# Cross-attention on eight cores: the mask's load in SyncE's queue, zeroing matmuls placed anew, and a new order of the work on TensorE, ScalarE and VectorE

## The chip, the cores and the metric

The kernel runs on all 8 cores of one Trainium2 chip, as one launch. Cores 0 to 3 are one die, cores 4 to 7 the other. The metric is the device time of the slowest core in microseconds (us). Each core has five engines with queues of their own: TensorE (PE; PEld are its weight loads), VectorE (DVE), ScalarE (ACT), GpSimd (POOL) and SyncE (SP), which here only issues transfers.

## The reference

```python
q = x @ Wq + bq;  k = ctx @ Wk + bk;  v = ctx @ Wv + bv      # x (4,512,512), ctx (4,64,512)
# 32 query heads of 16, 8 key/value heads of 16, 4 query heads share one key/value head
scores = einsum('bkgld,bksd->bkgls', q, k) / sqrt(16) + mask  # mask (4,1,512,64)
out = einsum('bkgls,bksd->bkgld', softmax(scores), v)
y = out.reshape(4,512,512) @ Wo + bo + x
return (y - mean(y)) * rsqrt(var(y) + 1e-6) * gamma + beta
```

Everything is float32.

## The kernel before

**Tiling.** Each core has 256 rows of x, which are one half of a batch, and that batch's 64 context rows. No core talks to another. The 256 rows are two tiles of 128 (t = 0, 1). The 512 columns of heads are four groups of 128 (c = 0 to 3); a group is 8 query heads, handled as two quads (q = 0, 1).

**Stages on TensorE, in the order of its program.** Six zeroing matmuls open PSUM banks (`ps_y` twice, `ps_s` four times). `spread_mask` (L257) spreads the mask over the partitions; it waits for the mask's load. `keys` (L241) waits for `ctx_wk` and makes the keys; VectorE adds their bias (`kt`, L577); `repeat_keys` (L250) copies them into place and VectorE makes `k_blk` (L518). `queries(c)` (L293) is a group's projection, eight matmuls, which may be issued as two halves of four by k; ScalarE adds the bias (`add_queries`, L430). `values` (L266) and `turn_values` (L274) make the values, with ScalarE between them (`vt_rep`, L484) and behind them (`v_blk`, L435). `scores(c)` (L305) adds scores onto the mask that ScalarE has put in the bank (`place_mask`, L460). VectorE takes the maximum (`peaks`, L527, and `max_parts`, L556 to L562), `shift(c)` (L317) subtracts it, and ScalarE takes the exponential (`exps`, L441). `outputs(c)` (L340) multiplies by the values, VectorE divides by the sums (L542, L547), `turn_outputs(c)` (L349) transposes, ScalarE and VectorE split the result into a high and a low part (`o_high` L450, `o_low` L567), and `project(c)` multiplies by Wo in three passes (L366, L367, L368), for c = 3 in one (L362). Wo itself is split into high parts by ScalarE (`wo_high`, L464) and low parts by GpSimd (`wo_low`, L639). `place(t)` (L445) puts x + bo into the output bank. VectorE ends with the layer norm of tile 0, then of tile 1 (L603 to L620).

**What sets the order.** Each engine's list of calls is written out by hand and runs in that order; waits between engines are semaphores. A stage that stands behind a waiting one on the same engine waits too. `keep_busy(n, bank)` issues n zeroing matmuls (L371) that compute nothing that is used. They go to bank `ps_y[:, 0]` while it holds nothing yet.

**Transfers.** SyncE issues all loads but the mask's, in a fixed order: `ctx_wk` (keys' weights, context and constants), `wq_x_top` (first group of Wq, half of x), `x_low`, Wq's group 1, `wv`, Wq's groups 2 and 3, then what the end needs. ScalarE issues the mask's load as its first instruction. The mask is 64 KB on 32 partitions.

Of the kernel before, what the change touches and what calls it, by code (L numbers as in the profile page):

```python
# [29 lines left out]
NT = T // P  # L30
# [4 lines left out]
HALF = S // 2  # L35
# [18 lines left out]
def cross_attention(nc, mask_s, wq_x_top, x_low, ctx_wk, wv, wq, wo, x_n, bo, gamma_beta, out):  # L54
    with ExitStack() as ctx:
# [9 lines left out]
        mask_s_sb = sb("mask_s_sb", [P, 2 * T])  # L65
# [6 lines left out]
        wv_sb = sb("wv_sb", [P, NK, P])  # L72
# [43 lines left out]
        ps_y = ps("ps_y", [P, NT, D])  # L116
# [6 lines left out]
        wv_in = sem("wv_in")  # L123
# [82 lines left out]

        @block.sync
        def _(sp):
            sp.dma_start(ctx_wk_raw[:], ctx_wk).then_inc(ctx_in, 16)
            sp.dma_start(wq_x_top_sb[:], wq_x_top).then_inc(x_top_in, 16)  # L210
            sp.dma_start(x_low_sb[:], x_low).then_inc(x_low_in, 16)
            sp.dma_start(wq_sb[:, 0], wq[0]).then_inc(wq_in[0], 16)
            sp.dma_start(wv_sb[:], wv).then_inc(wv_in, 16)
            for c in range(2, NC):
                sp.dma_start(wq_sb[:, c - 1], wq[c - 1]).then_inc(wq_in[c - 1], 16)
            sp.dma_start(res[:], x_n).then_inc(res_in, 16)
            sp.dma_start(bo_sb[:], bo.rearrange("(o n) -> o n", o=1).broadcast_to([P, D])).then_inc(bo_in, 16)
            for h in range(2):
                cs = slice(h * NC // 2, (h + 1) * NC // 2)
                sp.dma_start(wo_raw[:, cs, :], wo[:, cs, :]).then_inc(wo_in[h], 16)  # L220
            sp.dma_start(gamma_beta_sb[:], gamma_beta.rearrange("(o v) n -> o v n", o=1).broadcast_to([P, 2, D])).then_inc(gamma_beta_in, 16)

            sp.wait_ge(y_ready, 1)
            sp.dma_start(out[0], y[:, 0, :]).then_inc(stored[0], 16)
            for p in range(2):
                cols = slice(p * D // 2, (p + 1) * D // 2)
                sp.wait_ge(y_ready, 2 + p)
                sp.dma_start(out[1, :, cols], y[:, 1, cols]).then_inc(stored[1 + p], 16)
            for n in range(3):
                sp.wait_ge(stored[n], 16)  # L230

        @block.tensor
        def _(pe):
# [43 lines left out]
            def queries(c, ks=range(NK)):  # L277
                if c == 0:
                    pe.wait_ge(mask_kept, 1)
                    pe.wait_ge(x_top_in, 16)  # L280
                else:
                    pe.wait_ge(wq_in[c - 1], 16)
                weights = wq_first if c == 0 else wq_sb[:, c - 1]
                if c == 2:

                    pe.wait_ge(queries_added, 1)
                if c == 3:

                    pe.wait_ge(v_ready, GRP)
                for k in ks:  # L290
                    if c == 0 and k == NK // 2:
                        pe.wait_ge(x_low_in, 16)
                    last = mm(query_bank(c)[:, 0:T], weights[:, k, :], x_rows(k), start=k == 0 and c != 1, stop=k == NK - 1,  # L293
                              skip_group_check=True)
                if k == NK - 1:
                    last.then_inc(queries_done, 1)
# [77 lines left out]
            def keep_busy(n, bank):  # L374
                for _ in range(n):
                    zero_bank(bank)
# [5 lines left out]
                for q in range(QPC):  # L382
                    zero_bank(ps_s[:, c, q, :]).then_inc(s_opened, 1)
            spread_mask()
            keep_busy(1, ps_y[:, 0, :])
            keys()
            keep_busy(1, ps_y[:, 0, :])
            repeat_keys()
            keep_busy(1, ps_y[:, 0, :])
            queries(0)  # L390
            queries(1, (0, 1))
            scores(0)
            queries(1, (2, 3))
            values()
            queries(2, (0, 1))
            turn_values()
            scores(1)
            shift(0)
            queries(2, (2, 3))
# [1 line left out]
            shift(1)  # L401
            scores(2)
            outputs(0)
            scores(3)
            shift(2)
            outputs(1)
            turn_outputs(0)
            outputs(2)
            shift(3)
            project(0)  # L410
            turn_outputs(1)
            turn_outputs(2)
            for t in range(NT):
                outputs(3, tiles=(t,))
            project(1, (0,))
            turn_outputs(3, (0,))
            project(2, (0,))
            project(3, (0,))
# [5 lines left out]
        @block.scalar  # L424
        def _(act):
            go = nc.scalar.activation

            def add_queries(c):
                act.wait_ge(queries_done, c + 1)
                go(queries_t[:, c, :], query_bank(c)[:, 0:T], ACT.Identity, bias=early_sb[:, E_BQ + c:E_BQ + c + 1]).then_inc(queries_added, 1)  # L430

            def value_blocks():
                act.wait_ge(v_done, 1)
                for g in range(GRP):
                    go(v_blk[:, :, :, g, 0:HD].rearrange("p k h d -> p h k d"), ps_o[:, 0:2 * P].rearrange("p (h k d) -> p h k d", h=2, k=KVH),  # L435
                       ACT.Copy, scale=early_sb[:, E_VHEAD + g:E_VHEAD + g + 1]).then_inc(v_ready, 1)

            def exps(c):
                for q in range(QPC):
                    act.wait_ge(shifted, QPC * c + q + 1)  # L440
                    go(probs[:, c, q].rearrange("p h n -> p (h n)"), ps_s[:, c % 2, q, :], ACT.Exp).then_inc(exp_done, 1)  # L441

            def place(t):
                act.wait_ge(res_ready, t + 1)
                go(ps_y[:, t, :], res[:, t, :], ACT.Copy).then_inc(placed, 1)  # L445

            def o_high(c):
                act.wait_ge(o_t_done, NT * (c + 1))
                bank, _ = output_place(c, 0)
                go(o_hi[:, c, :], bank[:, 0:T], ACT.Copy).then_inc(o_hi_done, 1)  # L450

            def last_o(t):
                act.wait_ge(o_t_done, NT * (NC - 1) + t + 1)
                go(o_last[:, t * P:(t + 1) * P], turned_place(NC - 1, t), ACT.Copy).then_inc(o_last_done, 1)

            def place_mask(c):
                for q in range(QPC):
                    if c >= 2:
                        act.wait_ge(exp_done, QPC * (c - 2) + q + 1)
                    go(ps_s[:, c % 2, q, :], mask_sb[:], ACT.Copy).then_inc(mask_placed, 1)  # L460

            def wo_high(c):
                act.wait_ge(wo_in[c * 2 // NC], 16)
                go(wo_hi[:, c, :], wo_raw[:, c, :], ACT.Copy).then_inc(wo_hi_ready, 1)  # L464


            act.dma_start(mask_s_sb[0:HALF, :], mask_s).then_inc(mask_in, 16)
            act.wait_ge(eps_set, 1)
            go(table[:], eps[:], ACT.Exp)
            act.wait_ge(mask_spread, 1)  # L470
            go(mask_sb[:], ps_w[:], ACT.Copy).then_inc(mask_kept, 1)
            act.wait_ge(s_opened, 2 * QPC)
            act.wait_ge(mask_kept, 1)
            place_mask(0)
            place_mask(1)
            act.wait_ge(ctx_in, 16)
            for q in range(QPC):
                go(neg_pick[:, q, :].rearrange("p (g s) -> p g s", g=GRP),
                   early_sb[:, E_VHEAD:E_VHEAD + GRP].rearrange("p (g s) -> p g s", s=1).broadcast_to([P, GRP, HALF]),
                   ACT.Copy, scale=early_sb[:, E_NEG + q:E_NEG + q + 1]).then_inc(neg_pick_ready, 1)  # L480

            add_queries(0)
            act.wait_ge(vt_done, 1)
            go(vt_rep[:].rearrange("p h (g s) -> p h g s", g=GRP),  # L484
               ps_o[:, 0:S].rearrange("p (h o s) -> p h o s", h=2, o=1).broadcast_to([P, 2, GRP, HALF]),
               ACT.Identity, bias=early_sb[:, E_BV:E_BV + 1]).then_inc(vt_repeated, 1)
            add_queries(1)
            value_blocks()
            exps(0)
            place_mask(2)  # L490
            add_queries(2)
            add_queries(3)
            exps(1)
            place_mask(3)
            wo_high(0)
            act.wait_ge(y_opened, NT)
            place(0)
            exps(2)
            o_high(0)

            act.wait_ge(k_ready, NC)
            place(1)
            wo_high(1)
            wo_high(2)
            exps(3)
            o_high(1)
            o_high(2)
            for t in range(NT):
                last_o(t)

        @block.vector
        def _(dve):
# [78 lines left out]
            for c in range(1, NC - 1):  # L591
                invert_sums(c)
                divide(c)
            o_low(1)
            o_low(2)
            for t in range(NT):
                tile = slice(t, t + 1)
                invert_sums(3, tile)
                divide(3, tile)

            def measure(t):
                dve.wait_ge(y_done, t + 1)
# [133 lines left out]
```

## Time and profile before

| | us |
|---|---|
| median of 3 runs | 43.77 (43.72 to 43.79) |
| profiled execution, its own time | 44.19 |
| its span, on the slowest core (core 0) | 42.5 |
| spans of cores 1 to 7 | 41.0, 40.0, 41.9, 39.8, 41.2, 40.9, 41.3 |
| TensorE busy on core 0 | 33.6 |
| VectorE, ScalarE, GpSimd busy on core 0 | 21.3, 18.8, 9.4 |

The span runs from a core's first to its last instruction; the execution's own time is 1.7 us more than the longest span. Busy time of matmuls is modelled and says little by itself. What orders the work is read from the chain of work that ended last and from the order in time.

### The profile page before, as it was taken

How to read it: one execution, taken by the hardware profiler on the slowest of the kernel's cores; microseconds unless marked ns; L12 is line 12 of the kernel's file. 1: busy time of each engine (PE TensorE's matmuls, PEld its weight loads, DVE VectorE, ACT ScalarE, POOL GpSimd, SP SyncE). 2: the span in 40 equal slices, each digit the busy share in tenths (PEclk: the TensorE clock that was granted, in tenths of full speed). 3: DMA queues.
4: the chain of work that ended last, by engine and by line, in shares of the span. 5: the costliest groups of instructions: out<-in, count | busy, mean ns of one | idle time of the engine just before them, and what ended most of it. 6: DMA issues, size and time to landing. Idle time of an engine off the chain costs nothing.

```text
span 42.5 us, 788 instructions; the slowest of 8 cores (39.8 to 42.5 us)
## 1 busy us (share of the span) xinstructions
PE 33.6 (79%) x291; PEld 22.4 (53%) x291; DVE 21.3 (50%) x59; ACT 18.8 (44%) x40; POOL 9.4 (22%) x16
## 2 busy tenths in 40 slices
PE   1994830999999999999999988999999999900000
PEld 1220300858886668758846844797788748100000
DVE  1870000024900399069602989999439119998800
ACT  0850069940022007699979964589860201000000
POOL 2570000200000000000199208304990000505000
PEclk9999999555999999999999999999999999999995
DMA  0079959998998996982000000000000000006061
GB/s 0 6 123 362 254 212 265 257 228 324 374 378 174 185 152 224 417 359 96 0 0 15 0 0 0 0 15 0 0 0 8 0 0 0 0 0 247 0 214 33
DMA packets 2211, 5.23 MB, mean 123 GB/s; under 512 B 256, under 2 KB 512, under 8 KB 2208
## 3 DMA queue, kind: packets, MB, share of 16 engines
q1 hardware_dynamic: 2160, 5.12, 41.6%
q10 hardware_dynamic: 48, 0.07, 1.0%
q8 instruction: 2, 0.03, 0.3%
q14 instruction: 1, 0.01, 0.1%
HBM read 4.66 MB, written 0.52 MB: 122 GB/s over the span
## 4 chain that ended last, share of the span: by engine, by line
PE 59%; DVE 16%; DMA 15%; issue 1%; DVEq 1%
DMA ctx_wk_raw<-ctx_wk 15%; PE ps_w L293 9%; PE ps_s L305 8%; PE ps_s L317 5%; PE ps_y L293 5%; PE ps_o L293 4%; PE ps_s L340 4%; DVE stats L603 3%; DVE centred L612 3%; DVE half_max L527 3%; DVE y L620 3%; PE ps_y L250 3%; PE ps_y L366 3%; PE ps_o L241 3%; PE ps_w L340 3%; PE ps_y L371 3%
## 5 line engine op out<-in xcount | busy, mean ns | idle before, releaser
L527 DVE TRANSPOSE_TENSOR_REDUCE half_max<-ps_s 128x16 f32<-128x512 f32 x8 | 5.2, 694 | 6.5 <-PE ps_s L305 6.5
L653 POOL TENSOR_TENSOR res<-res,bo_sb 128x512 f32<-128x512 f32 x2 | 2.5, 1266 | 13.5 <-DVE max_rows L562 13.5
L639 POOL TENSOR_TENSOR wo_lo<-wo_raw,wo_hi 128x512 fp32r<-128x512 f32 x3 | 3.8, 1277 | 4.4 <-ACT wo_hi L464 2.4
L441 ACT ACTIVATE probs<-ps_s 128x512 f32<-128x512 f32 x8 | 4.3, 597 | 0.9 <-PE ps_s L317 0.9
L305 PE MATMUL ps_s<-queries_t,k_blk 64*128 64x256 f32 x32 | 4.5, 401 | 0.0
L460 ACT ACTIVATE ps_s<-mask_sb 128x512 f32<-128x512 f32 x8 | 4.4, 604 | 0.1
L305 PEld LDWEIGHTS ps_s<-queries_t,k_blk 64*128 64x128 f32 x32 | 2.8, 186 | 1.2 <-issue 1.1
L371 PE MATMUL ps_y<-zeros 128*128 128x512 bf16 x5 | 2.6, 567 | 0.9 <-POOL zeros L641 0.9
L577 DVE TENSOR_SCALAR kt<-ps_o,ctx_wk_raw 128x64 f32<-128x64 f32 x1 | 0.3, 284 | 5.4 <-PE ps_o L241 5.4
L366 PE MATMUL ps_y<-wo_hi,o_hi 128*128 128x512 f32 x6 | 2.8, 463 | 0.0
L317 PE MATMUL ps_s<-max_rows,neg_pick 128*128 128x512 bf16 x8 | 2.4, 384 | 0.3 <-DVE max_rows L562 0.3
L430 ACT ACTIVATE queries_t<-ps_w,ctx_wk_raw 128x256 f32<-128x256 f32 x2 | 1.0, 488 | 3.5 <-PE ps_w L293 3.5
L671 POOL TENSOR_TENSOR rstd<-var_eps,neg_half 128x1 f32<-128x1 f32 x2 | 1.1, 560 | 6.2 <-DVE var_eps L609 6.2
L241 PE MATMUL ps_o<-ctx_wk_raw 128*64 128x64 f32 x16 | 1.1, 321 | 1.6 <-DMA ctx_wk_raw<-ctx_wk 1.6
L367 PE MATMUL ps_y<-wo_lo,o_hi 128*128 128x512 f32 x6 | 2.4, 398 | 0.0
L368 PE MATMUL ps_y<-wo_hi,o_lo 128*128 128x512 f32 x6 | 2.4, 392 | 0.0
L603 DVE BATCH_NORM_STATS2 stats<-ps_y 128x6 f32<-128x512 f32 x2 | 1.4, 696 | 1.8 <-PE ps_y L362 1.8
L241 PEld LDWEIGHTS ps_o<-ctx_wk_raw 128*64 128x64 f32 x16 | 0.9, 221 | 2.3 <-DMA ctx_wk_raw<-ctx_wk 2.3
L518 DVE TENSOR_TENSOR k_blk<-ps_y,ctx_wk_raw 128x256 f32<-128x256 f32 x4 | 1.4, 417 | 1.3 <-PE ps_y L250 1.3
L362 PE MATMUL ps_y<-wo_raw,o_last 128*128 128x512 f32 x4 | 2.0, 591 | 0.0
L371 PE MATMUL ps_s<-zeros 128*128 128x512 bf16 x4 | 1.9, 635 | 0.0
L484 ACT ACTIVATE vt_rep<-ps_o,ctx_wk_raw 128x256 f32<-128x256 f32 x1 | 0.5, 473 | 3.1 <-PE ps_o L266 3.1
(88 smaller groups left out, 63.6 us busy)
## 6 DMA issues: line engine op xcount, KB each, us to landing
wo_raw<-wo SPq DMA_DIRECT2D x2, 512.0 KB, 12.4
wq_sb<-wq SPq DMA_DIRECT2D x3, 256.0 KB, 8.8
wq_x_top_sb<-wq_x_top SPq DMA_DIRECT2D x1, 512.0 KB, 7.3
res<-x_n SPq DMA_DIRECT2D x1, 512.0 KB, 9.6
gamma_beta_sb<-gamma_beta SPq DMA_DIRECT2D x1, 512.0 KB, 13.1
ctx_wk_raw<-ctx_wk SPq DMA_DIRECT2D x1, 392.0 KB, 6.5
x_low_sb<-x_low SPq DMA_DIRECT2D x1, 256.0 KB, 7.5
wv_sb<-wv SPq DMA_DIRECT2D x1, 256.0 KB, 8.6
```

What stands on the lines that cost most here:

```text
L241: last = mm(ps_o[side, 0:S], ctx_wk_sb[:, k, S + side.start:S + side.stop], ctx_wk_sb[:, k, 0:S], start=k == 0, stop=k == NK - 1)
L293: last = mm(query_bank(c)[:, 0:T], weights[:, k, :], x_rows(k), start=k == 0 and c != 1, stop=k == NK - 1, skip_group_check=True)
L305: last = mm(ps_s[:, c % 2, q, half * T:(half + 1) * T], k_blk[r, c, half, :], queries_t[r, c, :], start=False, stop=half == 1, skip_group_ ...
L317: mm(ps_s[:, c % 2, q, :].rearrange("p (h n) -> p h n", h=2), neg_pick[:, q, :], rows, start=False, stop=True, skip_group_check=True).then ...
L340: last = mm(bank[side, at:at + GRP * VW], probs[:, c, q, half, t * P + side.start:t * P + side.stop], v_blk[:, QPC * c + q, half].rearrang ...
L366: mm(ps_y[:, t, :], oh, wo_hi[:, c, :], start=False, stop=False, skip_group_check=True)
L371: return mm(bank, zeros[:, 0:1].broadcast_to([P, P]), zeros[:, 0:1].broadcast_to([P, D]), start=True, stop=True, skip_group_check=True)
L441: go(probs[:, c, q].rearrange("p h n -> p (h n)"), ps_s[:, c % 2, q, :], ACT.Exp).then_inc(exp_done, 1)
L460: go(ps_s[:, c % 2, q, :], mask_sb[:], ACT.Copy).then_inc(mask_placed, 1)
L527: v.tensor_reduce(half_max[:, q], ps_s[:, c % 2, q, :].rearrange("p (h n r) -> p h n r", h=2, r=BLK), AX.X, ALU.max, apply_transpose=True) ...
L603: v.bn_stats(stats[:, t, :], ps_y[:, t, :]).then_inc(stats_done, 1)
L639: gp.tensor_tensor(wo_lo[:, c, :], wo_raw[:, c, :], wo_hi[:, c, :].bitcast(F32), ALU.subtract).then_inc(wo_lo_ready, 1)
```

## The change

The mask's load goes from ScalarE's queue to the head of SyncE's, ahead of `ctx_wk`. `wv` is loaded ahead of Wq's group 1. Three zeroing matmuls stand behind the mask's spread where one stood, and the one ahead of `queries(0)` is gone. The values are computed ahead of `scores(0)` and `queries(1)` is whole behind it. Later, `outputs(1)`, `project(0)` and `outputs(3)` are issued in two parts with other stages between them. ScalarE splits Wo in other places, and VectorE serves tile 0 of group 3 ahead of `o_low(2)`.

```diff
 @block.sync
+            sp.dma_start(mask_s_sb[0:HALF, :], mask_s).then_inc(mask_in, 16)
             sp.dma_start(ctx_wk_raw[:], ctx_wk).then_inc(ctx_in, 16)
             sp.dma_start(wq_x_top_sb[:], wq_x_top).then_inc(x_top_in, 16)
             sp.dma_start(x_low_sb[:], x_low).then_inc(x_low_in, 16)
+            sp.dma_start(wv_sb[:], wv).then_inc(wv_in, 16)
             sp.dma_start(wq_sb[:, 0], wq[0]).then_inc(wq_in[0], 16)
-            sp.dma_start(wv_sb[:], wv).then_inc(wv_in, 16)
...
 @block.tensor
             spread_mask()
-            keep_busy(1, ps_y[:, 0, :])
+            keep_busy(3, ps_y[:, 0, :])
             keys()
             keep_busy(1, ps_y[:, 0, :])
             repeat_keys()
-            keep_busy(1, ps_y[:, 0, :])
             queries(0)
-            queries(1, (0, 1))
+            values()
             scores(0)
-            queries(1, (2, 3))
-            values()
+            queries(1)
+            turn_values()
             queries(2, (0, 1))
-            turn_values()
             scores(1)
...
             outputs(0)
+            outputs(1, (0,))
             scores(3)
             shift(2)
-            outputs(1)
+            outputs(1, (1,))
             turn_outputs(0)
             outputs(2)
             shift(3)
-            project(0)
+            project(0, (0,))
             turn_outputs(1)
+            project(0, (1,))
             turn_outputs(2)
-            for t in range(NT):
-                outputs(3, tiles=(t,))
+            outputs(3, tiles=(0,))
             project(1, (0,))
+            outputs(3, tiles=(1,))
             turn_outputs(3, (0,))
...
 @block.scalar
-            act.dma_start(mask_s_sb[0:HALF, :], mask_s).then_inc(mask_in, 16)
...
-            wo_high(0)
             act.wait_ge(y_opened, NT)
             place(0)
+            wo_high(0)
             exps(2)
+            wo_high(1)
             o_high(0)
+            wo_high(2)
...
             place(1)
-            wo_high(1)
-            wo_high(2)
             exps(3)
...
 @block.vector
             o_low(1)
+            invert_sums(3, slice(0, 1))
+            divide(3, slice(0, 1))
             o_low(2)
-            for t in range(NT):
-                tile = slice(t, t + 1)
-                invert_sums(3, tile)
-                divide(3, tile)
+            invert_sums(3, slice(1, 2))
+            divide(3, slice(1, 2))
```

TensorE's program from the mask's spread to `scores(1)`. The names are PSUM banks on the left of the arrow and operands on the right. Before:

```order
L257 MATMUL ps_w<-mask_s_sb,mask_pick 128x512
L371 MATMUL ps_y<-zeros 128x512
L241 MATMUL ps_o<-ctx_wk_raw 64x64 x8
L371 MATMUL ps_y<-zeros 128x512
L250 MATMUL ps_y<-kt,pick 64x64 x8
L371 MATMUL ps_y<-zeros 128x512
L293 MATMUL ps_w<-wq_x_top_sb 128x256 x2
L293 MATMUL ps_w<-x_low_sb,wq_x_top_sb 128x256 x2
L293 MATMUL ps_y<-wq_x_top_sb,wq_sb 128x256 x2
L305 MATMUL ps_s<-queries_t,k_blk 128x256 x4
L293 MATMUL ps_y<-x_low_sb,wq_sb 128x256 x2
L266 MATMUL ps_o<-ctx_wk_raw,wv_sb 64x64 x8
```

The same place of the changed kernel, in which every line number from SyncE's list on is one higher:

```order
L258 MATMUL ps_w<-mask_s_sb,mask_pick 128x512
L372 MATMUL ps_y<-zeros 128x512 x3
L242 MATMUL ps_o<-ctx_wk_raw 64x64 x8
L372 MATMUL ps_y<-zeros 128x512
L251 MATMUL ps_y<-kt,pick 64x64 x8
L294 MATMUL ps_w<-wq_x_top_sb 128x256 x2
L294 MATMUL ps_w<-x_low_sb,wq_x_top_sb 128x256 x2
L267 MATMUL ps_o<-ctx_wk_raw,wv_sb 64x64 x8
L306 MATMUL ps_s<-queries_t,k_blk 128x256 x4
L294 MATMUL ps_y<-wq_x_top_sb,wq_sb 128x256 x2
L294 MATMUL ps_y<-x_low_sb,wq_sb 128x256 x2
```

Two zeroing matmuls moved ahead of the keys or were added there, one ahead of the queries is gone, and the values stand ahead of the first scores, so that the scores no longer cut `queries(1)` in two.

TensorE's program near its end, from `shift(3)`'s projection of group 0 to the first tile's last transpose. `turn_outputs` is L349, `outputs(3)` the L340 rows. Before:

```order
L367 MATMUL ps_y<-wo_lo,o_hi 128x512
L368 MATMUL ps_y<-wo_hi,o_lo 128x512
L349 MATMUL ps_w<-ident,o_norm 128x128 x2
L349 MATMUL ps_s<-ident,o_norm 128x128 x2
L340 MATMUL ps_o<-v_blk,probs 64x68 x8
L340 MATMUL ps_s<-v_blk,probs 64x68 x8
L366 MATMUL ps_y<-wo_hi,o_hi 128x512
L367 MATMUL ps_y<-wo_lo,o_hi 128x512
L368 MATMUL ps_y<-wo_hi,o_lo 128x512
L349 MATMUL ps_o<-ident,o_norm 128x128
```

And in the changed kernel:

```order
L350 MATMUL ps_w<-ident,o_norm 128x128 x2
L367 MATMUL ps_y<-wo_hi,o_hi 128x512
L368 MATMUL ps_y<-wo_lo,o_hi 128x512
L369 MATMUL ps_y<-wo_hi,o_lo 128x512
L350 MATMUL ps_s<-ident,o_norm 128x128 x2
L341 MATMUL ps_o<-v_blk,probs 64x68 x8
L367 MATMUL ps_y<-wo_hi,o_hi 128x512
L368 MATMUL ps_y<-wo_lo,o_hi 128x512
L369 MATMUL ps_y<-wo_hi,o_lo 128x512
L341 MATMUL ps_s<-v_blk,probs 64x68 x8
L350 MATMUL ps_o<-ident,o_norm 128x128
```

The number of matmuls is the same; the projection of group 1's first tile now stands between the two tiles of `outputs(3)`.

## Rows read from the trace of the kernel before

**Rows 1.** Spans of cores, with the mean granted TensorE clock.
```profile
core 0: 42.5 us, clock 0.948
core 1: 41.0 us, clock 0.980
...
core 3: 41.9 us, clock 0.979
core 4: 39.8 us, clock 0.998
```

**Rows 2.** Core 0's chain that ended last, head: start, duration, what.
```profile
0.80 6.51 DMA ctx_wk_raw<-ctx_wk
...
7.35 1.12 PE ps_o L241 x16
...
10.15 0.54 PE ps_y L371
10.69 1.80 PE ps_w L293 x8
```

**Rows 3.** Core 0 in order of time: start, duration, work [idle before].
```profile
4.39 1.13 PE L257 MATMUL ps_w<-mask_s_sb,mask_pick 128*128 128x512 f32 x2 [0.70 <-DMA mask_s_sb<-mask_s]
...
5.35 0.38 PE L371 MATMUL ps_y<-zeros 128*128 128x512 bf16 x1
```

**Rows 4.** Core 0 by stretch: busy per engine, then granted clock, DMA share, GB/s.
```profile
10.00:10.60 0.60, 0.60 (x6) 0.43 (x3) 0.41 (x2) 0.00 (x0) 0.00 (x0) 0.50 1.06 410
...
10.70:11.00 0.30, 0.30 (x2) 0.28 (x2) 0.30 (x2) 0.00 (x0) 0.00 (x0) 0.98 1.39 444
```

**Rows 5.** Core 3 in order of time, mask's spread and what waits for `ctx_wk`.
```profile
4.92 2.08 PE L257 MATMUL ps_w<-mask_s_sb,mask_pick 128*128 128x512 f32 x2 [1.23 <-DMA mask_s_sb<-mask_s]
...
6.46 0.29 POOL L649 COPY v_blk<-ctx_wk_raw 128x64 f32<-128x64 f32 x1 [3.52 <-DMA ctx_wk_raw<-ctx_wk]
```

**Rows 6.** Core 4's chain that ended last, the same stages.
```profile
3.69 2.00 PE ps_w L257 x2
...
5.91 0.64 PE ps_o L241 x16
...
7.76 0.32 PE ps_y L371
8.08 1.73 PE ps_w L293 x8
```

**Rows 7.** Core 0 in order of time: SyncE's second issue, the first being at 0.80.
```profile
1.23 0.42 SPq L210 DMA_DIRECT2D wq_x_top_sb<-wq_x_top  x1
```

**Rows 8.** Core 0's chain from `scores(0)` to `queries(2)`.
```profile
12.49 0.86 PE ps_y L293 x4
13.35 1.06 PE ps_s L305 x8
...
15.48 0.61 PE ps_o L266 x16
16.09 1.06 PE ps_w L293 x4
```

**Rows 9.** Core 0's waits (total, times, longest us): the one of `shift(2)`.
```profile
PE ps_s L317 <- DVE max_rows L562: 0.3, 1, 0.3
```

**Rows 10.** Core 1's waits: the one of `queries(1)`.
```profile
PE ps_y L293 <- DMA wq_sb<-wq: 1.0, 1, 1.0
```

**Rows 11.** Core 0's chain, two tiles of `outputs(3)`, the projections and transpose behind them.
```profile
31.15 0.62 PE ps_o L340 x16
31.77 0.47 PE ps_s L340 x16
32.25 0.42 PE ps_y L366
...
33.14 0.11 PE ps_o L349
33.25 0.23 PE ps_y L366
```

## The prediction

> **What bounds the kernel now.** I read the spans of the cores first. The time is that of the slowest core, and the cores run the same program, yet they lie 2.7 us apart: core 0 takes 42.5 us, core 3 41.9, core 4 39.8 [rows 1]. Core 0 also has the lowest mean granted clock. So the question is what core 0 meets that core 4 doesn't.
>
> The chain of work that ended last answers it. On core 0 it starts with the load of `ctx_wk`, 6.51 us from its issue at 0.80; the keys start at 7.35, and from there the chain runs through TensorE almost without a gap [rows 2]. The view by stretch shows that this core's TensorE was granted half its full clock, 1.2 of 2.4 GHz, up to about 10.65, and the full clock behind it [rows 4]. What it had done before: the spread of the mask waited 0.70 us for its load, the zeroing matmul behind it ended at 5.73, and then TensorE sat idle for 1.62 us until the keys [rows 2, 3]. The price of the low clock is read by holding the two cores side by side. From the start of the keys to the start of `queries(0)` core 0 needs 10.69 - 7.35 = 3.34 us, core 4 needs 8.08 - 5.91 = 2.17 us [rows 2, 6].
>
> Core 3 is late in another way: its mask came so late that the spread began at 4.92 after 1.23 us of idling and took 2.08 us, so TensorE was busy with it when `ctx_wk` had landed at 6.46 [rows 5]. Core 4's spread waited for nothing and began at 3.69 [rows 6]. Three kinds of lateness, then: a late mask, a late `ctx_wk`, a low clock. Behind the head, TensorE is the bound on every core, with one idle time of 0.3 us in the middle, where `shift(2)` waits for VectorE's maximum [rows 9]. The end is VectorE's layer norm, which follows the first tile's last projection; it moves with it and isn't touched.
>
> **The change part by part.** I sum for core 0, from 42.5 us.
>
> *The mask at the head of SyncE's queue.* It is issued at 0.80 as before, but `ctx_wk` is now issued where the second transfer was, at 1.23: 0.43 us later [rows 2, 7], and so are all the loads behind it. The mask should land at least as early as core 4's, by 3.69 [rows 6], since nothing is issued beside it; that removes core 0's 0.70 and core 3's 1.23 us of waiting [rows 3, 5]. On core 0 this gains nothing by itself, as `ctx_wk` is later than the spread anyway. How much later does `ctx_wk` land? Bounds: 0, if its landing is set by how fast the bytes come, which are the same in all; 0.43, if by its issue. I take 0.30, nearer to the issue, because no row shows the engines waiting for bytes alone. The keys then start at 7.65.
>
> The Trainium skill (DMA: Bandwidth & Descriptors, Issuing engines are not separate DMA queues) says that issuing on several engines at once saves only the sequencer's issue time, which is small beside a transfer. By it the move costs the issue time and no more; with the whole 0.43 in the sum below, the result would be 0.13 worse at most. The step of 0.43 between two issues agrees; whether the landing follows it, no row here shows.
>
> *Three zeroing matmuls behind the spread.* With the spread at 3.69 at full rate (1.13, of which 0.96 to the next start [rows 3]) and three zeroings at 0.32 to 0.38 each [rows 3, 6], TensorE is done at about 5.6 to 5.8 on such a core and idles till 7.65. The sum of idling between 3.69 and the keys was 0.70 + 1.62 = 2.32 [rows 2, 3]; it is now 1.85 to 2.05. So the two added matmuls hardly cover the wait on the core that matters, and I take the clock to fall on it as before. They delay no one there, as they lie under the wait. On a core like 4, where `ctx_wk` lands early, they would cost about 0.6, which that core can afford: it is 2.7 us ahead [rows 1].
>
> *The zeroing ahead of `queries(0)` is gone.* At the low clock that is 0.54 [rows 2], at the full one 0.32 [rows 6], and it stood on the chain. Core 0 anew: keys, zeroing and repetition take 10.15 - 7.35 = 2.80, so they end at 10.45, and `queries(0)` starts at once. It has 0.2 us at the low clock, which costs 0.1, and 1.73 as on core 4 [rows 6]: it ends at 12.27 against 10.69 + 1.80 = 12.49 [rows 2]. Gain: 0.22, with the late `ctx_wk` in it. For the bounds 0 and 0.43 it is 0.37 and 0.15, as part of the delay falls into the time at the low clock.
>
> *Values ahead of the scores.* The work is the same, but each change between stages that fill the array differently costs: four query matmuls take 0.86 behind their like, and 1.06 behind scores or behind values [rows 8]. Before, the queries resumed behind scores, behind values and so on; now the values stand between `queries(0)` and `scores(0)`, and one such resumption is gone: gain 0.20. Bounds: 0 (the scores behind the values could wait for ScalarE's bias, which had 0.86 of cover and now has the 0.61 of the values [rows 8]) and 0.40 (two changes saved). `wv` is needed much sooner, but it now has the place in the queue of Wq's group 1, which was needed at that point before. On core 0 neither is waited for. Core 1 waited 1.0 us there [rows 10]; its wait ends up to 0.43 later, and its span goes from 41.0 [rows 1] to about 41.4, still not the slowest.
>
> *Half of `outputs(1)` ahead of `scores(3)`.* It puts 0.47 (16 such matmuls [rows 11]) into a place with 0.3 idle [rows 9]. Between 0 and 0.27 is gained; I take 0.12, since `shift(3)` also waits for VectorE's maxima, which get no faster.
>
> *`project(0)` and `outputs(3)` in parts.* A tile of `outputs(3)` costs 0.62 behind other work and 0.47 behind its like; a projection matmul costs 0.42 behind outputs and 0.23 otherwise [rows 11]. With a projection between the tiles, the second tile pays 0.15 again, and the transpose behind it pays about as much, 0.15. Loss: 0.30, bounds 0 and 0.5. What it could hide is a wait for the first tile's division, and there is no such wait now: the transpose and the projections stand in the chain without a gap [rows 11].
>
> *Wo's split, VectorE's order.* ScalarE and GpSimd are 18.8 and 9.4 us busy, and TensorE waits for neither in this part. Nothing is taken for it; the cover is TensorE's unbroken work. If the low part of a group came late, the projection behind it would wait, which I count for little.
>
> **Sum** on core 0: -0.22 - 0.20 - 0.12 + 0.30 = -0.24, from 42.5 to 42.26. The execution's own time was 44.19, the median of the runs is 43.77. I take the difference to the median: 43.77 - 0.24 = 43.53, told as 43.5. With all terms at one end it is -0.37 - 0.40 - 0.27 + 0 = -1.04 and at the other -0.15 + 0 + 0 + 0.50 = +0.35.
>
> **The rivals.**
>
> *The clock doesn't fall.* TensorE would be at work from its first zeroing without a pause to about 5.7, as the mask no longer keeps it waiting. If that is enough on a core like 0, keys to `queries(0)` take 2.17 - 0.32 = 1.85 from 7.65, and `queries(0)` ends at 9.50 + 1.73 = 11.23 instead of 12.49, 1.26 sooner. Core 0 would be at about 41.2, and the slowest would be one like core 1 at 41.4, so 1.1 less: 42.7. For it speaks that core 4, which waited for no mask, has a mean clock of 0.998 [rows 1]; against it, that the long idle time ahead of the late `ctx_wk` stays. The Trainium skill (TensorE: Matmul & The Clock Gate, Part 1: The HAM clock gate) has it that the throttled state is the default and activity releases it, which would work this way if the activity counted reaches to the keys. Chance 0.2.
>
> *Slower: `ctx_wk` lands much later.* If it queues behind the mask's packets and lands 1.2 us later, the keys start at 8.55. Of their 2.80 us 2.1 are at the low clock and the rest takes 0.35: `queries(0)` starts at 11.0 and ends at 12.73, 0.24 later; with the other terms (-0.02) that is +0.22: 44.0. It decides from about 1.0 us on. For it speaks that the mask itself, 64 KB alone in its queue, came as late as 4.92 on core 3 [rows 5]; against it, that its bytes are a sixth of those of `ctx_wk`. Chance 0.2.
>
> *It does nothing that shows.* The mask's landing isn't what the slowest core waits for, and the clock's gain of the removed zeroing is paid back by the tail at its upper bound (0.50): -0.04, time 43.7. Chance 0.1.
>
> **How the numbers follow.** My forecast has 0.5, with its own range 43.2 to 43.8. A measurement of this kernel can tell about 0.2%, 0.09 us. Of the forecast's 0.5, 0.36 is faster, 0.10 the same and 0.04 slower by its bounds; the clock's rival gives 0.2 to faster; the late transfer 0.17 to slower, 0.03 to the same; the last rival 0.02, 0.04 and 0.04. Sums: 0.58 faster, 0.17 the same, 0.25 slower. The range reaches from near the clock's rival to the late transfer: 42.9 to 44.0.
>
> **What would show it.** In the changed kernel's profile: the mask's spread at 3.69 on every core; `ctx_wk` landing 0.1 to 0.5 later than before where it was late; the slowest core still one with a stretch at the granted 1.2 GHz over its keys; `queries(0)` right behind the repetition; 0.6 us of values, then scores with no wait over 0.1; no wait for VectorE at `shift(2)`; and about 0.3 us more between `shift(3)` and the first tile's last projection. I'm wrong if the keys of the late cores run at the full clock, if `ctx_wk` moves by a microsecond either way, or if TensorE waits for `wv` or for Wo's low part on the slowest core.

## The result and the profile after

The changed kernel takes 42.73 us (42.53 to 42.80 in the undisturbed runs) against 43.78: a ratio of 0.975, 95% interval 0.971 to 0.979. That is 1.05 us faster, where I forecast 0.25 and a range from 42.9 on. The direction was right, the size and the range were wrong. Ratios compare undisturbed runs alone: here one run of four is left out, in which a single core took 47.6 us while the others kept to 41.3 or less.

The profiled execution took 42.80 us of its own. The spans of its cores, with the mean granted clock, answer to [rows 1]:

```profile
core 0: 40.8 us, clock 0.964
core 1: 41.1 us, clock 0.978
core 2: 40.5 us, clock 0.973
core 3: 40.7 us, clock 0.999
core 4: 40.6 us, clock 0.999
core 5: 40.4 us, clock 0.974
core 6: 40.7 us, clock 0.962
core 7: 39.7 us, clock 0.975
```

Before, the cores lay 2.7 us apart; now it is 1.4. Cores 2 and 4, the fastest of before, are even slower now (they had 40.0 and 39.8); what has changed is that no core is as late as core 0 and core 3 were. The same stages as in [rows 3, 5, 6], on core 1, now the slowest, in order of time (start, duration, work, idle before it and what ended it):

```profile
3.48 1.84 PE L258 MATMUL ps_w<-mask_s_sb,mask_pick 128*128 128x512 f32 x2
5.16 0.82 PE L372 MATMUL ps_y<-zeros 128*128 128x512 bf16 x3
6.27 0.69 PE L242 MATMUL ps_o<-ctx_wk_raw 128*64 128x64 f32 x16 [0.30 <-DMA ctx_wk_raw<-ctx_wk]
6.28 0.30 POOL L649 COPY v_blk<-ctx_wk_raw 128x64 f32<-128x64 f32 x1 [3.35 <-DMA ctx_wk_raw<-ctx_wk]
...
8.52 1.10 PE L294 MATMUL ps_w<-wq_x_top_sb 128*128 128x256 f32 x4 [0.32 <-DMA wq_x_top_sb<-wq_x_top]
...
10.94 0.69 PE L267 MATMUL ps_o<-ctx_wk_raw,wv_sb 128*64 128x64 f32 x16 [0.45 <-DMA wv_sb<-wv]
```

The spread starts at 3.48 on all eight cores, with no idle time ahead of it. The keys take 0.69 us, the duration at the full clock, where core 0 of before had 1.12 at the low one [rows 2, 4]; over the eight cores they take 0.69 on seven and 0.78 on one. The latest `ctx_wk` of the eight lands at 6.28 instead of 7.3. And what ends last ahead of the queries is new: the landing of `wq_x_top`, for which four cores besides this one wait, core 0 the longest:

```profile
8.56 1.10 PE L294 MATMUL ps_w<-wq_x_top_sb 128*128 128x256 f32 x4 [1.41 <-DMA wq_x_top_sb<-wq_x_top]
```

Behind it core 1 also waits for `wv`. Its chain that ended last, further on (start, duration, what), answers to [rows 8] and [rows 11]:

```profile
10.94 0.69 PE ps_o L267 x16
11.63 1.06 PE ps_s L306 x8
12.69 1.92 PE ps_y L294 x8
...
21.44 1.31 DVE half_max L527 x2
...
30.07 0.43 PE ps_y L367
...
30.97 0.62 PE ps_s L341 x16
31.59 0.26 PE ps_o L350
...
38.36 0.40 DVEq L55
```

The same places in the chain of before, on core 0:

```profile
23.11 1.30 DVE half_max L527 x2
...
39.75 0.40 DVEq L55
```

The account between the slowest cores of the two profiles: VectorE's maximum behind `scores(2)` starts at 21.44 against 23.11, 1.67 us sooner; from there to VectorE's end it takes 38.36 - 21.44 = 16.92 against 39.75 - 23.11 = 16.64, so 0.28 is given back. Together 1.39, the difference of the spans (42.5 and 41.1). The medians lie 1.05 apart, mainly because the profiled execution of before took 44.19 where the median is 43.78. All of the gain lies ahead of `scores(2)`'s end, in the loads, the zeroings and the middle order; the late orders cost.

**What I had overlooked in the profile of before.** I took the low clock to be a matter of core 0, whose granted clock said so. But the matmuls' own durations show it on four cores: 0, 3, 5 and 7 have keys of 1.12 us. Two that I had not shown, the keys of core 3, and the spread and the keys of core 5:

```profile
7.35 1.12 PE L241 MATMUL ps_o<-ctx_wk_raw 128*64 128x64 f32 x16
```
```profile
4.31 2.07 PE L257 MATMUL ps_w<-mask_s_sb,mask_pick 128*128 128x512 f32 x2 [0.62 <-DMA mask_s_sb<-mask_s]
...
6.74 1.12 PE L241 MATMUL ps_o<-ctx_wk_raw 128*64 128x64 f32 x16
```

They are two different cases. On core 0 the spread ran at the full clock (the next matmul starts 0.96 us behind it [rows 3]) and the keys, after 1.62 us of idling, at the low one: there the clock fell. On cores 3, 5 and 7 the spread already took 2.07 or 2.08 us [rows 5], and the low clock lasted into the repetition, which took 0.75 to 0.95 us where it takes 0.69 at the full clock: there it had not risen yet. In every profile TensorE starts low; the four zeroings ahead of the spread take 1.71 us, 0.43 each, where one at the full clock takes 0.22. Core 4 ran its spread low as well, 2.00 us [rows 6], and was at the full clock by its keys. I had put the spread in the sum at the full rate, 1.13.

All four cores had let TensorE idle 0.5 to 1.2 us for the mask, and they were the four slowest: 42.5, 41.9, 41.2 and 41.3 us, against 41.0 or less. Core 6 had idled 0.8 and was at the full clock from its spread on, so the idle time doesn't decide alone. Over the keys of core 3 the view by stretch says a granted clock of 1.00:

```profile
7.35:8.40 1.05, 1.05 (x17) 0.94 (x16) 0.00 (x0) 0.95 (x3) 0.00 (x0) 1.00 0.60 215
```

So before its first change the column tells nothing; the duration of a known matmul does. For the same reason core 4's mean of 0.998 [rows 1] says nothing of its first stages.

### The profile page after: what moved, and what is told of

Its sections match the earlier page's. It is cut to its first block, busy times and chain, and to the rows that moved or that the text cites. A ratio compares the mean times of both kernels' runs of the same rounds, so it can differ in the third digit from the quotient of the medians.

```text
span 41.1 us, 791 instructions; the slowest of 8 cores (39.7 to 41.1 us)
## 1 busy us (share of the span) xinstructions
PE 33.2 (81%) x292; PEld 21.7 (53%) x292; DVE 21.5 (52%) x59; ACT 19.1 (46%) x40; POOL 9.4 (23%) x16
## 4 chain that ended last, share of the span: by engine, by line
PE 41%; DVE 23%; DMA 20%; SPq 4%; issue 3%; DVEq 1%
DMA wv_sb<-wv 20%; PE ps_s L306 8%; DVE half_max L527 6%; PE ps_y L294 5%; PE ps_w L294 4%; PE ps_o L294 4%; PE ps_s L318 4%; DVE stats L603 3%; DVE centred L612 3%; DVE y L620 3%; PE ps_y L367 3%; PE ps_y L368 2%; PE ps_y L369 2%; PE ps_y L363 2%; PE ps_o L267 2%
## 5 line engine op out<-in xcount | busy, mean ns | idle before, releaser
L471 ACT ACTIVATE mask_sb<-ps_w 128x512 f32<-128x512 f32 x1 | 0.6, 597 | 3.1 <-PE ps_w L258 3.1
L465 ACT ACTIVATE wo_hi<-wo_raw 128x512 fp32r<-128x512 f32 x3 | 1.9, 636 | 0.0
L341 PEld LDWEIGHTS ps_s<-v_blk,probs 128*64 128x64 f32 x48 | 1.6, 137 | 0.6 <-issue 0.4
L341 PE MATMUL ps_o<-v_blk,probs 128*64 128x68 f32 x48 | 1.9, 227 | 0.0
```

The lines of the kernel that those rows point to most:

```text
L341: last = mm(bank[side, at:at + GRP * VW], probs[:, c, q, half, t * P + side.start:t * P + side.stop], v_blk[:, QPC * c + q, half].rearrang ...
```

## The experiments

The theories: **head start** (loads issued together hold each other up, and the mask must be issued ahead of the large ones), **one queue** (it is the shared queue that matters; Q in the expectations), **zeroings** (the added matmuls keep up the clock; Z), and what the orders are worth. The runs beside which a kernel is given are those of the kernel before on the same chip.

**e1, the mask's load alone.**

```diff
+            sp.dma_start(mask_s_sb[0:HALF, :], mask_s).then_inc(mask_in, 16)
             sp.dma_start(ctx_wk_raw[:], ctx_wk).then_inc(ctx_in, 16)
...
-            act.dma_start(mask_s_sb[0:HALF, :], mask_s).then_inc(mask_in, 16)
```

> The kernel before with one edit: the mask's load at the head of SyncE's queue, none from ScalarE's. Theory Q (queue): the late ctx_wk came from two queues being served side by side, so ctx_wk now lands by 6.5 us on all cores, the clock's fall goes with the idle time, and most of the gain is here: 42.9 us (42.7 to 43.1). Theory Z (zeroings): the clock is kept up by the two more zeroing matmuls, so without them ctx_wk may land earlier but some core still has a stretch at 1.2 GHz over its keys: 43.4 us. My forecast's step (ctx_wk 0.3 us later): 43.7 us or more.

Measured: ratio 0.975 (0.970 to 0.981) to the 43.76 beside it, as much as the whole change, but from three of six runs (42.47 to 42.84). In the other three (43.52 to 44.52) one core was late, at 41.8 to 42.8 us, and the median of all six is 43.18. The profile is of the run of 43.52. In it the keys are at the full clock on seven cores and take 0.98 us on one, with a single zeroing behind the spread. Even where TensorE idled for `ctx_wk`, as on core 1, they are:

```profile
3.48 1.91 PE L258 MATMUL ps_w<-mask_s_sb,mask_pick 128*128 128x512 f32 x2
5.19 0.63 PE L372 MATMUL ps_y<-zeros 128*128 128x512 bf16 x1
6.65 0.69 PE L242 MATMUL ps_o<-ctx_wk_raw 128*64 128x64 f32 x16 [0.83 <-DMA ctx_wk_raw<-ctx_wk]
```

Here `ctx_wk` lands at 6.66, no earlier than three of the four late cores of before had it, and the keys are at the full clock all the same. The theory of the queue had the gain right and this part wrong: a `ctx_wk` as late as this doesn't bring the low clock. A wait for it as long as core 0's 1.62 us of before came back in no profile, so what that one did isn't settled by this.

**e2, the zeroings alone.**

```diff
             spread_mask()
-            keep_busy(1, ps_y[:, 0, :])
+            keep_busy(3, ps_y[:, 0, :])
...
             repeat_keys()
-            keep_busy(1, ps_y[:, 0, :])
```

> The kernel before with one edit: three zeroing matmuls behind the mask's spread, none ahead of queries(0); the mask stays in ScalarE's queue. Theory Q: ctx_wk still lands at 6 to 7.3 us on about half of the cores, the slowest core gains 0.3 to 0.5 from the removed zeroing: 43.4 us. Theory Z: no core loses its clock, 42.9 us or less.

Measured: slower by 1.2%, ratio 1.012 (1.006 to 1.017). Both theories missed. Core 5, the slowest:

```profile
4.50 2.07 PE L257 MATMUL ps_w<-mask_s_sb,mask_pick 128*128 128x512 f32 x2 [0.81 <-DMA mask_s_sb<-mask_s]
5.53 0.29 POOL L648 COPY v_blk<-ctx_wk_raw 128x64 f32<-128x64 f32 x1 [2.59 <-DMA ctx_wk_raw<-ctx_wk]
6.37 1.48 PE L371 MATMUL ps_y<-zeros 128*128 128x512 bf16 x3
7.79 1.12 PE L241 MATMUL ps_o<-ctx_wk_raw 128*64 128x64 f32 x16
```

Here the late spread runs at the low clock, and the zeroings stand behind it at the low clock too, 1.48 us, while `ctx_wk` has been there since 5.53. They don't fill a wait, they are one, and the keys are still at the low clock on two cores. The theory of the zeroings is refuted.

The same profile separates the late mask from the low clock. The two cores with keys of 1.12 us take 42.2 and 42.3 us, the other six 40.7 or less. Among the six is core 7, whose mask was the latest of all:

```profile
5.01 1.12 PE L257 MATMUL ps_w<-mask_s_sb,mask_pick 128*128 128x512 f32 x2 [1.32 <-DMA mask_s_sb<-mask_s]
```

Its clock had risen by then, its keys took 0.69 us, and it was done within 40.7. What a late mask costs is the low clock, where it comes with one, more than the wait.

**e3, both.** The diffs of e1 and e2 together.

> The kernel before with both edits, the mask's load and the zeroings; all orders and the loads' order behind it as before. Theory Q and Z both: 42.7 us, that is, the orders add nothing. If the orders in the middle are worth the 0.20 of my sum and the late ones cost the 0.28 that the traces show between scores(2) and the first tile's last projection, the changed kernel and this one are within 0.1 us.

Measured: 0.972 (0.966 to 0.979), median of all runs 42.98: within its uncertainty the same as e1 and as the changed kernel. That agrees with the second reading, by which the middle order's gain and the late orders' cost cancel; e4 and e9 below measure the two.

**e5, one zeroing instead of three in the changed kernel:**

```diff
             spread_mask()
-            keep_busy(3, ps_y[:, 0, :])
+            keep_busy(1, ps_y[:, 0, :])
```

> The changed kernel with one zeroing matmul behind the spread instead of three. The trace of the changed kernel shows queries(0) waiting for wq_x_top till 8.3 to 8.6 us on six of eight cores, so the two zeroings are hidden there: 42.7 us, the same. If they keep the clock up (theory Z), some core shows 1.12 us keys and it is 43.1 us or more. If they delay the cores whose ctx_wk is early and nothing else ends last there, it is 42.5 us.

Measured: median 43.05, but from 42.32 to 44.41 (three runs up to 42.68, three from 43.42), too wide to tell it from 42.7. (The expectation counts six cores that wait for `wq_x_top`; in the changed kernel's profile there are five.) In the trace the keys take 1.04, 0.98 and 0.76 us on three cores, so a little more of the low clock is left, but they start at 5.75, where the changed kernel's core 3 starts them at 6.57. Every one of its cores is done within 40.7 us.

**e6, the mask at SyncE's head and `ctx_wk` from ScalarE at the same time.**

```diff
-            sp.dma_start(ctx_wk_raw[:], ctx_wk).then_inc(ctx_in, 16)
...
+            act.dma_start(ctx_wk_raw[:], ctx_wk).then_inc(ctx_in, 16)
             act.wait_ge(eps_set, 1)
```

> The changed kernel with ctx_wk issued from ScalarE's queue at 0.8 us, beside the mask from SyncE's at the same time. One queue alone matters (the two are served side by side and hold each other up): the mask lands 3 to 4 us after its issue instead of 1.8 and ctx_wk at up to 7 us on some core, 43.5 us. If the extra 0.43 us of issue is what counts: ctx_wk lands 0.4 earlier, the mask is as early as now, 42.5 us.

**e8, the kernel before with SyncE's loads held back.**

```diff
+            sp.wait_ge(ones_set, 1)
             sp.dma_start(ctx_wk_raw[:], ctx_wk).then_inc(ctx_in, 16)
```

> The kernel before, the mask still in ScalarE's queue at 0.8 us, but SyncE's loads wait until VectorE's ones are set, so that ctx_wk is issued at about 1.55 instead of 0.80. If what counts is that nothing is issued within some tenths of a us beside the mask (a head start), the mask lands by 3.0 us after its issue on every core and the cores come closer together, 43.2 us in spite of loads that come 0.75 later. If what counts is that both are in one queue, the mask still takes up to 4 us, ctx_wk lands at up to 8, and it is 44.4 us.

The two belong together. The mask's row in the list of transfers of each (size in KB, then us from issue to landing), e6 on core 1 and e8 on core 4:

```profile
mask_s_sb<-mask_s SPq DMA_DIRECT2D x1, 64.0 KB, 3.5
```
```profile
mask_s_sb<-mask_s ACTq DMA_DIRECT2D x1, 64.0 KB, 1.8
```

| | `ctx_wk` issued behind the mask | mask, issue to landing, 8 cores | `ctx_wk`, issue to landing |
|---|---|---|---|
| before, two queues | 0.0 us | 2.9 to 4.1 | 3.4 to 6.5 |
| e6, two queues | 0.0 | 2.6 to 3.8 | 3.5 to 5.0 |
| after, one queue | 0.43 | 1.8 to 1.9 | 3.3 to 5.0 |
| e8, two queues | 0.73 | 1.8 to 1.9 | 3.1 to 4.2 |

The mask in SyncE's queue is late when `ctx_wk` is issued beside it, and early in ScalarE's queue when it isn't. That one queue is needed is refuted; that the head start makes the mask early is shown. Over all profiles the mask takes 1.7 to 2.4 us where it has a head start (eleven profiles) and 2.6 to 4.2 where it has none (before, e2, e6).

The times follow less sharply. e6 has a median of 43.80 beside 43.72, so no gain is left in its median, though all loads behind `ctx_wk` go out some 0.4 us earlier; its runs go from 42.56 to 44.04. In its profile core 1 is the slowest, 42.1 us, with keys of 1.12 us again behind a spread that waited 0.69. Core 6 is nearly as late, 41.9, with keys at the full clock; it waited for another load:

```profile
PE ps_w L293 <- DMA x_low_sb<-x_low: 1.8, 1, 1.8
```

e8's runs were 42.75, 43.36, 44.16 and one of 175.11, so its time stays unclear; in the profiled one core 4 waited 1.5 us for Wq's group 1. Late landings of the loads behind `ctx_wk` are what is left of the lateness in these profiles: in e10's too a single core, at 42.1 us, waited 2.0 us for `wv`. No run here says what makes them late.

**e4, the late orders back**, from `outputs(0)` on, on TensorE, ScalarE and VectorE; the head as changed.

```diff
             outputs(0)
-            outputs(1, (0,))
             scores(3)
             shift(2)
-            outputs(1, (1,))
+            outputs(1)
...
-            outputs(3, tiles=(0,))
+            for t in range(NT):
+                outputs(3, tiles=(t,))
             project(1, (0,))
-            outputs(3, tiles=(1,))
```

> The changed kernel with the orders from outputs(0) on put back as before on TensorE, ScalarE and VectorE. If the split projections and outputs cost what the traces show (11.99 us against 11.71 from the end of scores(2) to the first tile's last projection): 42.45 us. If they gain something that the trace of the slowest core hides: 42.7 us or more.

**e7, a part of them**: half of `outputs(1)` stays ahead of `scores(3)` and ScalarE's order stays new, and of the rest

```diff
-            project(0, (0,))
+            project(0)
             turn_outputs(1)
-            project(0, (1,))
             turn_outputs(2)
-            outputs(3, tiles=(0,))
+            for t in range(NT):
+                outputs(3, tiles=(t,))
             project(1, (0,))
-            outputs(3, tiles=(1,))
```

with VectorE's order as before.

> The changed kernel with project(0) and outputs(3) whole again, as before, on TensorE, and VectorE's late order as before; half of outputs(1) stays ahead of scores(3), ScalarE's order stays the new one. By the traces: shift(3) at 5.56 us behind the end of scores(2) as in the changed kernel, then the 6.03 of before to the first tile's last projection: 11.6 against 11.99 of the changed kernel and 11.71 of before, so 42.35 us. If place(1) or the split of Wo is late for a whole project(0): 42.6 us or more.

Measured: e4 42.44 (42.22 to 42.62), ratio 0.971 (0.967 to 0.975); e7 42.49 (42.21 to 42.98). From VectorE's maximum behind `scores(2)` to its end e4 takes 37.60 - 20.96 = 16.64 us on core 5, the value of before:

```profile
20.96 1.30 DVE half_max L525 x2
...
37.60 0.40 DVEq L55
```

e7 takes 38.47 - 21.86 = 16.61 on core 0. So the order that e7 takes back costs 0.3 in the trace and about as much in the time (42.49 against 42.73), and half of `outputs(1)`, with ScalarE's new order beside it, is worth 0.03. e7 also puts VectorE's order back, but the 0.3 stands on TensorE: in the changed kernel's chain above the second tile of `outputs(3)` takes 0.62 and the transpose 0.26, before they took 0.47 and 0.11 [rows 11].

**e9, the middle back:**

```diff
-            sp.dma_start(wv_sb[:], wv).then_inc(wv_in, 16)
             sp.dma_start(wq_sb[:, 0], wq[0]).then_inc(wq_in[0], 16)
+            sp.dma_start(wv_sb[:], wv).then_inc(wv_in, 16)
...
             queries(0)
-            values()
+            queries(1, (0, 1))
             scores(0)
-            queries(1)
-            turn_values()
+            queries(1, (2, 3))
+            values()
             queries(2, (0, 1))
+            turn_values()
```

> The changed kernel with the values behind scores(0) again, queries(1) cut in two, and wv loaded behind Wq's group 1, as before. By the traces the stretch from the start of queries(0) to scores(2)'s end is 12.4 us with the new order and 12.57 with the old one and no zeroing matmul ahead (e3): 0.15 us slower than the changed kernel. If the place of wv in the queue is what counts, the difference is 0.4 or more, since core 0 of e1 waited 1.3 us for Wq's group 1.

**e12, the changed kernel once more**, on the chip of e9 to e11.

> The changed kernel as it is, once more, on the chip of these runs, so that the others have it beside them: 42.7 us. Its tail costs 0.28 more than before by the traces, so e7's edit beside it should be 0.3 us faster.

Measured: e9 42.98 (42.88 to 43.22), e12 42.71 (42.53 to 43.05), a difference of 0.27. On core 5 of e9, one of its two slowest at 41.1 us, Wq's group 1 is waited for:

```profile
PE ps_y L294 <- DMA wq_sb<-wq: 0.5, 1, 0.5
```

as core 1 of the changed kernel waits for `wv`. The middle order, with the loads' order that belongs to it, is worth 0.27, near the 0.2 of my sum; which share the place in the queue has, these two don't tell.

**e10 and e11, variants of e7**: in e10 SyncE also waits for VectorE's ones between the mask and `ctx_wk`, in e11 there is one zeroing instead of three (the diff of e5).

```diff
             sp.dma_start(mask_s_sb[0:HALF, :], mask_s).then_inc(mask_in, 16)
+            sp.wait_ge(ones_set, 1)
             sp.dma_start(ctx_wk_raw[:], ctx_wk).then_inc(ctx_in, 16)
```

> The kernel of e7 with SyncE's loads from ctx_wk on held until VectorE's ones are set, at about 1.55 instead of 1.23. If the mask's head start is what keeps the loads together, the mask is as early (1.8 us), ctx_wk lands 3.1 to 4.2 us after its issue as in e8, at 5.8 at the latest, and the time is 42.3 to 42.5 us in spite of loads issued 0.32 later. If the 0.43 of the changed kernel were enough and bytes bound the rest, it is 0.2 to 0.3 slower than e7: 42.75 us.

> The kernel of e7 with one zeroing matmul behind the spread. The fast runs of e5 (42.32 to 42.68) lay a little below those of the changed kernel, e7's median is 42.49. If the two zeroings cost something on cores whose ctx_wk is early and for which no load is late: 42.3 us. If wq_x_top's landing sets the start of queries(0) anyway: 42.5 us.

Measured: e10 42.44 (42.19 to 43.78), with `ctx_wk` landing 3.0 to 4.5 us after its issue and at 6.02 at the latest; a longer head start brings `ctx_wk` no nearer and loses nothing that shows. e11 42.38 (42.11 to 42.94), ratio to the 43.81 beside it 0.965 (0.959 to 0.971). It beats both kernels: the changed kernel beside it had 42.71.

## Why the prediction was wrong

The step that failed is "I take the clock to fall on it as before". The sum has no term for keys at the full clock, though my own rival priced them at 1.26 us on core 0, more than any term of the sum.

- *The mask by 3.69, worth nothing on core 0, and the clock falls as before.* The first part held (3.48). The second failed. With the mask beside the loads (before, e2, e6) 7 of 24 cores have keys of 1.12 us. All seven are among the eleven cores whose spread waited 0.5 us or more for the mask. With the mask ahead (the eleven other profiles) no spread waits and none of 88 cores has such keys; the worst are 1.04 once and 0.98 twice, in e5 and e1, which have a single zeroing behind the spread. On six of the seven the clock hadn't risen yet, which I had seen nowhere: I took the spread at the full rate, and TensorE's work to end at 5.6 to 5.8, where core 6 of the changed kernel starts its keys at 6.60, just as its clock rises. Core 0 of before is the seventh, and the only one whose clock fell. It had waited 0.70 us for the mask and 1.62 for `ctx_wk`; which of the two did it stays open, since no other core in any profile waits more than 0.91 for `ctx_wk`. My sum expected such a wait on the slowest core again; there it was 0.30.
- *`ctx_wk` lands 0.30 later.* Wrong. I set bounds of 0 and 0.43, as if a load could only lose by going second. The latest landing went from 7.3 to 6.28 in the profiles, and in e1 it was 6.66: no later in absolute time though issued 0.43 later. In the other profiles with the head start the latest is 5.7 to 6.8, in e2 without it 6.6. How much of that is the head start and how much chance between executions isn't settled; e6 had 5.0 us from issue to landing without any.
- *The zeroings hardly matter on the slowest core.* Right as far as the runs tell (e11, with one, is no slower than e7 with three), and by themselves they harm (e2).
- *The zeroing ahead of `queries(0)`, -0.22.* Missed by a term: `queries(0)` now stands directly behind the repetition and takes 1.92 us on the cores that don't wait (core 3 here), against 1.73 behind the zeroing [rows 6]. Of the removed 0.32 only 0.13 is gained at the full clock. On the slowest core a wait for `wq_x_top` took its place, which I hadn't seen coming, and behind such a wait `queries(0)` takes 1.97 (core 0 here).

```profile
8.50 1.92 PE ps_w L294 x8
```

- *Values ahead, -0.20.* Right in size (e9: 0.27 with the loads' order), with an added wait of 0.45 for `wv` on core 1, which I had put on such a core and called not the slowest. It is the slowest now.
- *Half of `outputs(1)`, -0.12, and the split projections, +0.30.* Measured together +0.28 against my +0.18, 0.3 of it the split, which was right. The 0.3 us of idling ahead of `shift(2)` moved to `shift(3)`, as I had feared in part.

The rival "the clock doesn't fall" gave 42.7 with core 1 as the slowest at 41.4; its mechanism is nearest to what happened, at 42.73 with core 1 at 41.1. I gave it 0.2, because I weighed the idle time ahead of the late `ctx_wk` on one core and didn't look at the durations on the others. That its number fits so well is luck: it had `ctx_wk` at 7.65 and left out the middle's gain and the tail's cost, which cancel, and it made core 1 late by Wq's group 1, where it was `ctx_wk`, `wq_x_top` and `wv` (0.30, 0.32 and 0.45 us).

On the clock, TensorE starts low in every profile, and on cores 3, 5 and 7 of before, which had waited for the mask, it rose later than on cores 1, 2 and 4, which had waited 0.25 us at most and ran their keys in 0.69. The Trainium skill (TensorE: Matmul & The Clock Gate, Part 1: The HAM clock gate) calls the throttled state the default, which activity releases. The spread of 2.08 us and the keys of 1.12 on core 3 of before, behind 1.23 us of waiting, agree with it.

On the queues, the Trainium skill (DMA: Bandwidth & Descriptors, Issuing engines are not separate DMA queues) says that loads issued by different engines interleave. The mask's 3.5 us beside `ctx_wk` in e6 against 1.8 in e8 agree. The Trainium skill says there too that issuing on several engines at once saves only the issue time. Here it also had a price: the mask took 2.6 to 4.2 us where both were issued at once, 1.7 to 2.4 where they weren't.

## What to carry to other kernels

When a small load and a large one are issued together, the small one pays: here 64 KB beside 392 KB took 2.6 to 4.2 us instead of 1.7 to 2.4. So issue what the first matmul waits for alone, some tenths of a us ahead (0.43 and 0.73 did it here), from whichever queue. In a program on eight cores whose time is the slowest's, read every core's row for the first stages before you cost a change on one, and read the clock there from the duration of a known matmul. Zeroing matmuls are work like any other; where the wait that they should fill doesn't come, they stand in the way.

## What the hardware showed that I had not expected

A 64 KB load takes 1.7 to 2.4 us from issue to landing when 0.43 us or more pass before the next load is issued, and 2.6 to 4.2 when one of 392 KB is issued beside it, whichever of the two queues it is in (e8 and e6). The column of the granted clock reads 1.00 over matmuls that run at half rate (keys of 1.12 us on core 3 of before), as long as the record has no change yet. Eight query matmuls take 1.73 us behind a zeroing matmul, 1.92 directly behind the repetition (cores 3, 4 and 6 of the changed kernel) and 1.97 behind a wait for their load (core 0). The zeroing between them bears part of that itself: it takes 0.32 us there [rows 6], where one behind the spread takes 0.22.
